# Another order of VectorE's work within a step of the attention stage

## The edit

Within VectorE's step the scaling of the values and the sum of the keys stand ahead of both normalisations, and the lower part of the tokens is made right after the upper part, in the same step, ahead of the second statistics. No operation is added or dropped, and no other engine's order is touched.

```diff
@@ -419,31 +419,28 @@
         def step(blk, n):
             at = blk * B + n
             there = [has(blk, n, lag) for lag in range(LAST + 1)]
-            if there[5]:
-                dve.wait_ge(x1_hi_done, done(at - 5))
-                dve.tensor_tensor(x1_lo[:, :], xw[:, seq(n, 5), :], x1_hi[:, :].bitcast(F32), ALU.subtract).then_inc(x1_split, 1)
             if there[4]:
                 dve.wait_ge(t1_mm, done(at - 4))
                 layer_stats(dve, g, tiles(T1), st[:, 0], mv[:, 0], bn1_done, done(at - 4), mv1_done)
-            if there[7]:
-                dve.wait_ge(rs2_done, done(at - 7))
-                dve.wait_ge(u2_mm, done(at - 8))
-                norm(T2, xn2, 1, xn2_done)
             if there[3]:
                 old = bass.ds(seq(n, 3), 1)
                 dve.wait_ge(z_done, done(at - 3))
                 dve.wait_ge(va_done, done(at - 3))
                 dve.tensor_scalar(qv[:, seq(n, 3), :], zz[:, :], nva[:, old], va[:, old], ALU.mult, ALU.add).then_inc(v_done, 1)
-            if there[4]:
-                dve.wait_ge(rs1_done, done(at - 4))
-                dve.wait_ge(u1_mm, done(at - 5))
-                norm(T1, xn1, 0, xn1_done)
             if there[1]:
                 one = bass.ds(seq(n, 1), 1)
                 dve.wait_ge(ek_done, done(at - 1))
                 dve.wait_ge(kv_done, done(at - 2))
                 dve.scalar_tensor_tensor(out=kk[:, :], in0=ex[:, 1, :], scalar=1.0, in1=re[:, 1, :],
                                          op0=ALU.min, op1=ALU.add, accum_out=ksum[:, one]).then_inc(k_done, 1)
+            if there[7]:
+                dve.wait_ge(rs2_done, done(at - 7))
+                dve.wait_ge(u2_mm, done(at - 8))
+                norm(T2, xn2, 1, xn2_done)
+            if there[4]:
+                dve.wait_ge(rs1_done, done(at - 4))
+                dve.wait_ge(u1_mm, done(at - 5))
+                norm(T1, xn1, 0, xn1_done)
             if there[2]:
                 j, two = at - 2, bass.ds(seq(n, 2), 1)
                 dve.wait_ge(coef, done(j))
@@ -474,6 +471,8 @@
                 dve.wait_ge(h_mm, part_done(at - 5, FT - 1))
                 apart(dve, g)
                 dve.tensor_copy(x1_hi[:, :], xw[:, k, :]).then_inc(x1_hi_done, 1)
+                dve.wait_ge(x1_hi_done, done(at - 4))
+                dve.tensor_tensor(x1_lo[:, :], xw[:, k, :], x1_hi[:, :].bitcast(F32), ALU.subtract).then_inc(x1_split, 1)
             if there[6]:
                 dve.wait_ge(t2_mm, done(at - 6))
                 layer_stats(dve, g, tiles(T2), st[:, 1], mv[:, 1], bn2_done, done(at - 6), mv2_done)
```

## The computation

```python
def _block(x, p):
    residual = x
    q, k, v = x @ Wq + bq, x @ Wk + bk, x @ Wv + bv
    Q, K = elu(q) + 1.0, elu(k) + 1.0
    KV = einsum('nsh,nsh->nh', K, v)
    Ksum = sum(K, axis=1)
    Z = 1.0 / (Q * Ksum[:, None, :] + EPS_Z)
    V = Q * KV[:, None, :] * Z
    attn = gelu(V @ Wo + bo)
    x = _layernorm(attn + residual, ln1_s, ln1_b)
    residual = x
    h = gelu(x @ Wf1 + bf1)
    ff = gelu(h @ Wf2 + bf2)
    return _layernorm(ff + residual, ln2_s, ln2_b)
```

## Baseline

| | |
|---|---|
| median of three runs | 3813.66 us (3813.44 to 3815.4) |
| the profiled execution's own time | 3815.31 us |
| its span | 3813.5 us |
| mean granted TensorE clock | 0.969 of full speed |
| busy over the whole span: TensorE / VectorE / ScalarE / GpSimd | 92% / 84% / 76% / 53% |
| busy from 1200 to 1400 us, in the attention stage, in the same order (us of 200) | 197.75 / 181.95 / 185.85 / 102.73 |

### One profiled run, no edit

The page is one execution under the profiler, slowest core; times in us unless marked ns, Lnnn a source line. Parts: engine busy times, 40 slices in busy tenths (PEclk is TensorE's granted clock), DMA queues, the critical chain, the costliest instruction groups (busy, mean ns, idle before and its releaser), DMA issues. The chain is left out here.

```text
span 3813.5 us, 94289 instructions
## 1 busy us (share of the span) xinstructions
PE 3521.6 (92%) x25840; PEld 2441.2 (64%) x25841; DVE 3201.1 (84%) x10926; ACT 2885.7 (76%) x6075; POOL 2017.1 (53%) x2310
## 2 busy tenths in 40 slices
PE   7999859679999999999999995999999989999997
PEld 5777648535555555555555663777777567777755
DVE  6888656559998989898989994999998889999976
ACT  2333435489999999999999994899997479999944
POOL 1322337645555555555455554777775267777712
PEclk9999979889999999999999997999999999999998
DMA  1000121200000000000000000000000000000001
GB/s 33 10 11 10 41 70 51 74 20 2 8 2 7 2 7 2 7 2 7 2 7 2 4 1 34 1 0 0 0 0 7 0 3 0 0 0 0 0 0 45
DMA packets 58047, 45.11 MB, mean 12 GB/s; under 512 B 7389, under 2 KB 51490, under 8 KB 57762
## 3 DMA queue, kind: packets, MB, share of 16 engines
q1 hardware_dynamic: 53282, 34.06, 3.0%
q0 software_dynamic: 4608, 9.45, 0.9%
HBM read 30.38 MB, written 13.11 MB: 11 GB/s over the span
## 5 line engine op out<-in xcount | busy, mean ns | idle before, releaser
L270 PE MATMUL bank<-a_hid,a_w_f 128*128 128x512 f32 x1024 | 525.4, 596 | 0.0
L965 ACT ACTIVATE l_pb<-l_sm,l_nmx,l_rs 128x128 f32<-128x128 f32 x1024 | 494.4, 493 | 0.1
L380 ACT ACTIVATE a_hid<-bank,a_cols 128x512 f32<-128x512 f32 x512 | 347.4, 687 | 73.4 <-PE bank L46 71.9
L416 DVE TENSOR_SCALAR a_xn<-bank,a_mv,a_rstd 128x128 f32<-128x128 f32 x1024 | 347.6, 401 | 16.0 <-POOL a_rstd L494 5.9
L44 PE MATMUL bank<-a_x_lo,a_w_f_hi 128*128 128x512 f32 x512 | 345.3, 674 | 15.2 <-DVE a_x_lo L424 13.9
L494 POOL TENSOR_TENSOR a_rstd<-a_ve,a_mhalf 128x4 f32<-128x4 f32 x256 | 319.6, 1248 | 21.3
L492 POOL TENSOR_SCALAR a_ve<-a_mv 128x4 f32<-128x4 f32 x256 | 71.8, 281 | 417.0 <-DVE a_mv L75 417.0
L505 POOL TENSOR_TENSOR a_y<-a_ffo,xw_all 128x512 f32<-128x512 f32 x128 | 195.8, 1530 | 143.8 <-ACT a_ffo L386 143.5
L1058 DVE CUSTOM_DVE_ANT_0 l_sm<-bank,l_band 128x128 f32<-128x128 f32 x1024 | 233.4, 283 | 35.6 <-PE bank L819 33.2
L509 POOL TENSOR_TENSOR a_y<-a_att,xw_all 128x512 f32<-128x512 f32 x128 | 165.0, 1289 | 169.1 <-ACT a_att L398 169.1
L70 DVE BATCH_NORM_STATS2 a_st<-bank 128x6 f32<-128x128 f32 x1024 | 226.4, 281 | 22.2 <-PE bank L255 17.7
(11 more groups left out here) (309 smaller groups left out, 11289.8 us busy)
## 6 DMA issues: line engine op xcount, KB each, us to landing
l_xt<-in_L_attn_hidden_states SPq DMA_DIRECT2D x64, 64.0 KB, 1.7
x_tok<-xw_all SPq DMA_DIRECT2D x16, 256.0 KB, 2.3
gn_y<-y_tok SPq DMA_DIRECT2D x16, 256.0 KB, 2.8
a_w_f<-in_L_attn_Wf SPq DMA_DIRECT2D x16, 256.0 KB, 2.8
out_x<-n_xn SPq DMA_DIRECT2D x16, 256.0 KB, 2.3
ex_w<-in_L_ffn_W SPq DMA_DIRECT2D x8, 256.0 KB, 4.7
l_w_qkv<-in_L_ffn_wqkv SPq DMA_DIRECT2D x2, 768.0 KB, 4.4
ex_xin<-x_tok,src_all POOLq DMA_INDIRECT x72, 2.6
```

What stands on the lines that cost most here:

```text
L270: return pe.matmul(bank[:, F, :], w_f2[:, f, :], hid[:, f, :], start=(f == 0), stop=(f == FT - 1))
L380: act.activation(hid[:, f, :], bank[:, H + f % 2, :], ACT.Gelu_apprx_tanh, bias=col_f1(b, f)).then_inc(h_done, 1)
L416: last = dve.tensor_scalar(dst[:, c, :], tiles(src)[:, c, :], mv[:, i, c, 0:1], rstd[:, i, c:c + 1], ALU.subtract, ALU.mult)
L965: a = act.activation(pb[:, c % 2, h, :], sm[:, h, :], ACT.Exp, bias=nmx[:, h:h + 1], scale=rs[:, cc, h:h + 1], accum_out=psum[:, c % 2, h: ...
```

## A guess before measuring

A loop through ScalarE, VectorE and TensorE in the attention stage was to set the step at 12.75 us against 11.46: 1.29 us more over 128 steps, 165 us, giving 3979 us, range 3920 to 4030.

## Timing with the edit

Change in run time: +1.5%.

The changed kernel takes 3873.96 us (three runs, 3868.72 to 3874.6) against 3813.66 us before: a ratio of 1.0150, 95% interval 1.0136 to 1.0164, slower by 60 us.

What follows compares the result with a forecast made beforehand.

Steps and rivals of the forecast that it cites:

- VectorE would idle at the scaling: Attention stage: VectorE's own work does not grow, but it idles at the values' scaling, waiting for ScalarE's factor.
- The rival that it weighed: Attention stage: ScalarE draws ahead, the factor is ready at the scaling, 13.9 us return, 3800 us; faster had chance 0.04.
- the term for the keys' sum: VectorE's keys' sum in the attention loop, put in with 1.61 us; it may be shorter at another time in the step.
- the forecast loop of 12.75 us: Attention stage, ScalarE to VectorE to TensorE: 5.73 + 0.54 + 1.61 + 1.35 + 3.52 us, without signals' time, setting the step.
- its 11.46: Attention stage before the change: one step takes 11.46 us, from one fourth hidden tile to the next.
- the signal of 0.28 us, which it named but did not count: Signals' own time in the attention loop: said to add some, left out of the 12.75 us, no size given.
- The forecast that it could at best return 13.9 us by itself: Attention stage: the lower part's move can return only TensorE's waits for it, 13.9 us, already absorbed under the longer step.

## Review

### Why the prediction was right on the cause and wrong on the size

**The main cause** is a loop through three engines that the new order lengthens. It goes from the fourth hidden tile through ScalarE's chain to the values' factor, then on VectorE through the scaling, the keys' sum and the second normalisation, then through TensorE's transposes and its fixed order to the next fourth hidden tile. Of the 16 steps of a block, 9 run in a loop of the program with addresses from registers and 7 are written out; in the changed kernel the loop through the engines takes 12.08 us in the looped steps, 11.75 to 11.85 us in the written-out ones, and sets the step. TensorE's own pace is 11.40 us: in a kernel without that loop nearly all steps take it, with TensorE busy for 198.67 of 200 us. The program goes from 3813.66 to 3873.96 us. Three runs took something out of that loop, each in another place, and each took the whole loss away: with the keys' sum back behind the normalisations the kernel took 3810.67 us, with the second normalisation back ahead of the scaling 3799.9 us, and with VectorE's new order kept and the factor made earlier on ScalarE 3814.37 us. Fewer collisions with GpSimd do not explain these gains: the keys' sum takes at most 0.87 us in all three and at most 0.69 in the changed kernel, and GpSimd's addition of the second residual takes 1.27 to 1.34 us in the mean, against 1.27 there.

**The forecast of slower, and its mechanism, held.** It named this loop and that VectorE would idle at the scaling: 106.8 us of such waiting stand in the trace of the changed kernel from 830 to 2290 us, against 1.4 before. The rival that it weighed, that the factor would be ready whenever VectorE reached the scaling, did not happen.

**The size failed: 165 us forecast, 60 measured, and 3979 us with a range from 3920 against 3873.96.** The step that failed is the term for the keys' sum in the forecast loop of 12.75 us, put in with 1.61 us. The measured terms of VectorE below run from one start to the next, as one operation starts shortly before the end of the one ahead of it (the scaling is 0.55 us long, and the keys' sum starts 0.46 us after it).

| term of the loop | forecast | changed kernel, looped step |
|---|---|---|
| ScalarE, fourth hidden tile to the factor | 5.73 | 5.74 |
| signal to the scaling | not counted | 0.28 |
| scaling | 0.54 | 0.46 |
| keys' sum | 1.61 | 0.61 |
| second normalisation to the transposes | 1.35 | 1.42 |
| TensorE to the next fourth hidden tile | 3.52 | 3.58 |
| sum | 12.75 | 12.09 |

The 1.61 us belonged to the place, not to the operation. In the kernel before, the keys' sum started at 1313.23 while GpSimd's addition of the second residual ran from 1313.02 to 1314.30, and it ended 0.54 us after it. That addition in the timeline of before:

```profile
1313.02 1.28 POOL L505 TENSOR_TENSOR a_y<-a_ffo,xw_all 128x512 f32<-128x512 f32 x1 [1.11 <-ACT a_ffo L386]
```

In the changed kernel the sum starts at 1315.97 and is over at 1316.66, before that addition begins at 1317.42. Before, its durations ran from 0.68 to 1.70 us, with 57 of 127 above 1.2; after, all lie between 0.67 and 0.69. The change thus also removed a collision, worth 1.00 us of the forecast loop. The prediction did say that the sum may be shorter elsewhere, but put the length of a step with a collision into its number, although the trace of before has the sum at 0.68 to 0.70 us in 68 of its 127 records. With 0.61 its own loop would have been 11.75 us, 0.29 above its 11.46, or 37 us over 128 steps, which is too little: the signal of 0.28 us, which it named but did not count, makes up most of the rest, and the two misses worked against each other.

That addition gained too: 1530 ns in the mean before, 1273 after. The Trainium skill's GPSIMD Engine Reference, section Specifications, says that GpSimd's interfaces to SBUF are shared with VectorE, with contention, among others, with VectorE instructions that have two SBUF inputs. The keys' sum reads two tiles in SBUF, and the trace agrees: 0.68 us alone, 1.61 us beside the addition.

**Two smaller steps.** The forecast took one step length for all. The 12.08 us hold for the 9 looped steps of a block; the written-out ones take 11.75 to 11.85, so that the mean is 11.99. And it took one interval, 11.46 us, for the step of before, whose mean was 11.57, as looped steps there mostly alternated between 11.4 and 11.7 and steps at a block's border were longer. By means the stage lost (11.99 - 11.57) x 127 = 53 us, as the spans show.

**That the lower part's new place would be worth nothing under the longer step held.** With the order alone the kernel took 3870.42 us, with both 3873.96, and their ratios' intervals overlap. The forecast that it could at best return 13.9 us by itself did not hold: with the lower part alone moved the kernel took 3840.66 us, 25.6 us more than before. The trace there shows another collision with GpSimd, an operation on the queries of 1.52 us instead of 0.42, and TensorE's values' product waiting behind it; no run isolates that. So the two parts' costs do not add: 25.6 and 55 us alone, 60 together. In the changed kernel VectorE has idle time at the scaling, and the queries' operation takes 0.42 us.

### What to carry to other kernels

When engines are all nearly full, look for the chain that comes back on itself once a step, and add its terms from one event to the same event of the next step; an operation moved into it costs its length even where its engine has time to spare, and one moved out gives it back though the idle time stays. Take an operation's length from a place like the one it goes to: one that meets a contending neighbour is no measure of it elsewhere. An order of work on one engine decides collisions on others, so two moves that look independent need to be timed alone and together.

### What the runs showed of the hardware

Where VectorE's keys' sum (128 x 512, two SBUF inputs) and GpSimd's addition met in the kernel before, only one of the two paid, with few exceptions: either the sum took 1.34 to 1.70 us and the addition its usual 1.27, or the sum took its 0.68 us and the addition 1.51 to 1.90. Where the addition's record began 0.12 to 0.49 us before the sum's, the sum paid (57 times); where it began at most 0.08 us before it, or after it, the addition paid (60 times), so the earlier record does not always win. The one that paid ended 0.55 us (the sum) or 1.14 us (the addition) after the other, most of its whole length. With the tokens' lower part alone moved, the one-input operation on the queries goes from 0.42 to 1.52 us just behind the start of an addition of 1.29 us.

In the changed kernel, where VectorE waits for ScalarE's factor, 0.28 us pass from the factor's end to the start of VectorE's scaling in looped steps, whose addresses come from registers, and 0.04 us in most written-out ones. On a chain that sets the step that is 0.24 us of it. Whether it is the register work, and which of it, no run isolates.
